# A third layer's low part by an accumulating transfer instead of a subtraction

## The chip, the cores and the metric

One Trainium2 chip, 8 cores, each with an eighth of the batch and no traffic between them. The metric is the device time in microseconds of the slowest core, as the median of several executions. The profile is one execution, on the slowest of its cores (core 2).

## The reference

A compressed interaction network of three layers on `x0` of 512 x 32 x 64 (batch, fields, depth). With `h = x0` at the start, each layer computes

```python
xk = relu(einsum('bhd,bmd,ohm->bod', h, x0, Wk) + bias)   # 128 outputs o
```

The first two layers give their first 64 outputs to the result and hand the other 64 on as `h`; the third gives all 128. The result is the sum over the depth d of what each layer gives, 256 columns per batch row. All is fp32.

## The kernel before

**Tiling.** A core has 64 batch rows times 64 depths, 4096 columns, in 8 tiles of T = 512 columns. In a tile the pairs (h, m) are laid along the 128 partitions in chunks. The second and third layer have 16 chunks each, in four groups q = 0 to 3 of G = 4 chunks; the first has one group of four chunks and a narrow one. For each group DVE multiplies the operand (held in PSUM bank `HP`) with shifted rows of X, 128 x 2048 products at a time; PE multiplies the products by the weights and adds all groups of a layer up in one PSUM bank `ACC`.

**High and low parts.** A chunk is multiplied either whole, as fp32, or split: ACT converts the product to fp32r (`ZH`, line 495), POOL or DVE subtracts it from the product, which gives the low part (`ZL`, lines 453 and 372), and PE makes three fp32r matmuls: high product with high weight (line 649), high with low weight (653), low with high weight (660). The kind of a group (`kind`, line 80) says who does what: "pool" (product in SBUF `ZS`, POOL subtracts), "vector" (product in PSUM `ZP`, DVE subtracts), "mixed" (some chunks whole, line 641, the others split by POOL), "dmix" (the same, by DVE), "plain" (all whole). In the third layer of a tile group 0 is "vector", 1 and 3 are "pool", 2 is "mixed" with three whole chunks and one split. In the last tile, group 2 is "dmix" and group 3 "vector".

**Order.** `GROUPS` (line 55) is written out by hand: step i takes the first layer of tile i, the second of tile i - 1, the third of tile i - 2. PE follows that order group by group, first the matmuls with the high part, then those with the low one. POOL follows it for the groups that it subtracts (`POOL_NO`), DVE and ACT follow lists of their own (lines 394 to 440 and 573 to 627). In the last tile the order of groups is 0, 1, 3, 2. Every engine goes through its instructions in order; semaphores count what is done.

**Slots.** `ZS` and `ZH` have four slots, `ZL` three, used in turn; a producer waits until the slot's former content has been used. DVE waits for the subtraction of the product that held its slot, or for PE's use of its whole chunks; ACT waits for PE's use of the high part and for the subtraction; POOL waits for PE's use of the low part. The two `ACC` banks alternate between layer steps.

**Weights.** The weights of the split chunks are staged in the X buffer's fourth slot (`WS`), from which ACT makes the high part `WH` (line 571) and POOL the low part `WL` (line 439). The remaining whole chunks have their weights in `WF`. SP issues all loads and the transfers that lay out `H`; the load of X for a tile from the fifth on waits for DVE's last product of the tile four before (line 279).

Of the kernel before, what the change touches and what calls it, by code (L numbers as in the profile page):

```python
# [121 lines left out]
SPLIT_NO, SLOT_NO = numbered("pool", "vector", "mixed", "dmix"), numbered("pool", "plain", "mixed", "dmix")  # L124
VECTOR_NO = numbered("vector")
VECTORS, SPLITS, SLOTTED = list(VECTOR_NO), list(SPLIT_NO), list(SLOT_NO)

# [18 lines left out]
def cin_kernel(nc, xrows, xdup, w1, w1t, w2, w3, bias, out):  # L146
# [4 lines left out]
    with ctx:  # L151
# [9 lines left out]

        W1, W1T, W5 = sb("W1", [128, G, OUT]), sb("W1T", [128, G, OUT]), sb("W5", [128, OUT])
        W1H, W1L = sb("W1H", [128, G, OUT], f32r), sb("W1L", [128, G, OUT], f32r)
        WF = {n: sb(f"WF{n}", [128, G * Q - NP[n], OUT]) for n in (1, 2)}
        WH = {n: sb(f"WH{n}", [128, NP[n], OUT], f32r) for n in (1, 2)}
        WL = {n: sb(f"WL{n}", [128, NP[n], OUT], f32r) for n in (1, 2)}
        bias_sb = sb("bias_sb", [128, 3])
# [13 lines left out]
        staged = X[:, 3, :, :].rearrange("p j (g o) -> p (j g) o", g=G)  # L181
        WS = {1: staged[:, 0:NP[1], :], 2: staged[:, NP[1]:NP[1] + NP[2], :]}

# [21 lines left out]
        plain_used = sem("plain_used")  # L205
        high_ready, high_used = sem("high_ready"), sem("high_used")
        low_by_pool, low_by_dve, low_used = sem("low_by_pool"), sem("low_by_dve"), sem("low_used")
        direct_done = [sem("direct_done2"), sem("direct_done3")]
# [14 lines left out]
        def _(sp):  # L223
# [15 lines left out]
            def load_weights(layer, wd):  # L239
                n = NP[layer]  # L240
                sp.dma_start(WS[layer], wd[:, 0:n, :]).then_inc(ws_loaded[layer], 16)
                sp.dma_start(WF[layer][:, :, :], wd[:, n:G * Q, :]).then_inc(wf_loaded[layer], 16)
# [14 lines left out]
            sp.dma_start(W1[:, :, :], w1[:, 0:G, :]).then_inc(w1_loaded, 16)  # L257
            sp.dma_start(W1T[:, :, :], w1t).then_inc(w1_loaded, 16)
            for c in range(FIRST, G):
# [14 lines left out]
            for i in range(2, TILES + 2):  # L274
                t = i + 1
                if live(t) and t > HEADS:
                    load_xd(t)
                    if t >= XSLOTS:
                        sp.wait_ge(product_ready, SLOT_NO[ENDS[t - XSLOTS, 2]] + 1)
                    load_x(t)  # L280
                spread_hidden(i - 2, 1)
                if t == HEADS:
                    load_xd(t)
                    sp.wait_ge(w_low[1], 1)
                    sp.wait_ge(w_low[2], 1)
# [13 lines left out]
        def _(dve):  # L299
# [12 lines left out]
            def product(t, layer, q):  # L312
# [86 lines left out]
            for i in range(2, TILES):  # L399
                product(i, 0, 0)  # L400
                narrow(i)
                product(i - 1, 1, 0)
                product(i - 1, 1, 1)
                product(i - 1, 1, 2)
                sum12(i - 1)
                low(i - 1, 1, 0)
                product(i - 1, 1, 3)
                product(i - 2, 2, 0)
                product(i - 2, 2, 1)
                product(i - 2, 2, 2)  # L410
                low(i - 2, 2, 0)
                product(i - 2, 2, 3)
# [9 lines left out]
            product(t - 1, 2, 2)  # L422
            low(t - 1, 2, 0)
            product(t - 1, 2, 3)
            product(t, 2, 0)
            product(t, 2, 1)
            low(t, 2, 0)
            product(t, 2, 3)
# [6 lines left out]
        @block.gpsimd  # L435
        def _(pool):
            def low_weights(layer):
                pool.wait_ge(w_high[layer], 1)
                nc.gpsimd.tensor_tensor(WL[layer][:, :, :], WS[layer], WH[layer][:, :, :],  # L439
                                        ALU.subtract).then_inc(w_low[layer], 1)  # L440
# [5 lines left out]
            for g in POOL_NO:  # L446
                if g == (2, 0, 0):
                    low_weights(2)
                n, m, c = SPLIT_NO[g], SLOT_NO[g], slice(split_chunks(*g).start, G)
                if n >= LSLOTS:  # L450
                    pool.wait_ge(low_used, n - LSLOTS + 1)
                pool.wait_ge(high_ready, n + 1)
                nc.gpsimd.tensor_tensor(ZL[:, n % LSLOTS, c, :], ZS[:, m % PSLOTS, c, :], ZH[:, n % HSLOTS, c, :],  # L453
                                        ALU.subtract).then_inc(low_by_pool, 1)

        @block.scalar
        def _(act):
            def wait_use(u):

                t, layer, lay = USES[u]  # L460
                if layer == 0:
                    act.wait_ge(narrow_ready, t + 1)
                else:
                    act.wait_ge(product_ready, SLOT_NO[LAST_OF[USES[u]]] + 1)
# [32 lines left out]
            def wait_acc(t, layer):  # L497

                last = ENDS[t, layer]
                if last in SPLIT_NO:  # L500
                    act.wait_ge(low_used, SPLIT_NO[last] + 1)
# [67 lines left out]
            def high_weights(layer):  # L569
                act.wait_ge(ws_loaded[layer], 16)  # L570
                nc.scalar.activation(WH[layer][:, :, :], WS[layer], ACT.Copy).then_inc(w_high[layer], 1)  # L571

# [57 lines left out]
        def _(pe):  # L630
# [14 lines left out]
            def split_high(g, acc, wh, wl, first):  # L645
                n, chunks = SPLIT_NO[g], split_chunks(*g)
                pe.wait_ge(high_ready, n + 1)
                for k, c in enumerate(chunks):
                    nc.tensor.matmul(acc, wh[:, k, :], ZH[:, n % HSLOTS, c, :], start=(first and k == 0), stop=False)  # L649
                if wl is W1L:  # L650
                    pe.wait_ge(w1_low, 1)
                for k, c in enumerate(chunks):
                    last = nc.tensor.matmul(acc, wl[:, k, :], ZH[:, n % HSLOTS, c, :], start=False, stop=False)  # L653
                last.then_inc(high_used, 1)

            def split_low(g, acc, wh, end):
                n, chunks = SPLIT_NO[g], split_chunks(*g)
                wait_low(pe, g)
                for k, c in enumerate(chunks):
                    last = nc.tensor.matmul(acc, wh[:, k, :], ZL[:, n % LSLOTS, c, :],  # L660
                                            start=False, stop=(end and k == len(chunks) - 1))
                last.then_inc(low_used, 1)

            def narrow(t, acc, end):
# [3 lines left out]
            def weights_of(t, layer, q):  # L668

                if layer == 0:  # L670
                    return W1H, W1L
                split = split_chunks(t, layer, q)
                k = ORDER[layer].index(G * q + split.start)
                return WH[layer][:, k:k + len(split), :], WL[layer][:, k:k + len(split), :]

            def first_part(t, layer, q):
# [9 lines left out]
                if g in ((0, 1, 1), (0, 2, 0)):  # L686
                    pe.wait_ge(w_high[layer], 1)
                    pe.wait_ge(w_low[layer], 1)
                if t == 0 and layer and q == MIXED:
                    pe.wait_ge(wf_loaded[layer], 16)  # L690
                chunks = range(split_chunks(*g).start)
                if len(chunks):
                    if layer == 0:
                        w = [W1[:, c, :] for c in chunks]
                    else:
                        places = [ORDER[layer].index(G * q + c) for c in chunks]
                        w = [WS[layer][:, k, :] if k < NP[layer] else WF[layer][:, k - NP[layer], :] for k in places]
                    plain(g, acc, w, chunks, q == 0,
                          layer > 0 and g == ENDS[t, layer] and g not in SPLIT_NO)
                if g in SPLIT_NO:  # L700
                    split_high(g, acc, *weights_of(*g), q == 0)
# [5 lines left out]
            def second_part(t, layer, q):  # L707
                g = t, layer, q
                if g in SPLIT_NO:
                    split_low(g, ACC[BANK[t, layer]][:, :], weights_of(*g)[0], g == ENDS[t, layer])  # L710

# [50 lines left out]
```

## Time and profile before

| | |
|---|---|
| median of 3 executions | 245.24 us (244.88 to 245.48) |
| span of the profiled execution, first to last instruction of core 2 | 241.9 us (the 8 cores: 239.4 to 241.9) |
| PE, DVE, ACT, POOL busy | 227.0, 207.7, 186.6, 202.7 us |
| moved by DMA | 25.72 MB, queue q1 busy 33.9% of 16 engines |

The profiled execution is known by its span; the median stands 3.3 us above it, which holds what lies before the first and after the last instruction. Times in the rows are from the start of the span. A "piece" of the chain of waits is a run of instructions of one line, with its start and length; its times for PE are those at which matmuls end, and stand about 0.16 us behind the starts in the timeline.

### The profile page before, as it was taken

The numbers are of one execution on the slowest core, as the hardware profiler recorded it, in microseconds if no ns is written. First come the engines' busy times: TensorE is split into PE (matmuls) and PEld (weight loads), VectorE is DVE, ScalarE is ACT, GpSimd is POOL, SyncE is SP. The second block draws the span as 40 slices with busy tenths as digits, with TensorE's granted clock in tenths as the row PEclk, the third lists the DMA queues.
The fourth block names the chain that finished last, engine by engine and source line by source line (L and its number), as shares of the span: only waits on it lengthen the run. The fifth ranks groups of instructions, "written<-read, shape, count | busy, mean of one in ns | idle before, by whom it ended". The sixth has DMA issues, their size and how long they took to land.

```text
span 241.9 us, 2499 instructions; the slowest of 8 cores (239.4 to 241.9 us)
## 1 busy us (share of the span) xinstructions
PE 227.0 (94%) x830; PEld 157.9 (65%) x830; DVE 207.7 (86%) x111; ACT 186.6 (77%) x276; POOL 202.7 (84%) x59
## 2 busy tenths in 40 slices
PE   7566899978999999999999999999999999999994
PEld 3212555756678776768677777768677767866871
DVE  0527989999999997999799997999799999966961
ACT  3139758796999699996989699987989698948631
POOL 1206897599999999999999999999999998998700
PEclk9989799999999999999999999999999999999999
DMA  6899990781821265022801183010101010001000
GB/s 147 259 294 369 262 326 10 200 269 45 345 47 23 66 217 173 0 53 88 320 20 43 45 295 98 0 43 0 43 3 45 0 43 3 1 0 45 0 5 5
DMA packets 7277, 25.72 MB, mean 106 GB/s; under 512 B 1632, under 2 KB 2016, under 8 KB 6368
## 3 DMA queue, kind: packets, MB, share of 16 engines
q1 hardware_dynamic: 7264, 25.57, 33.9%
q8 instruction: 6, 0.10, 0.2%
q14 instruction: 7, 0.06, 0.1%
HBM read 21.56 MB, written 0.07 MB: 89 GB/s over the span
## 4 chain that ended last, share of the span: by engine, by line
PE 81%; ACT 5%; issue 4%; DMA 3%; POOL 2%; DVE 2%; SPq 1%; ACTq 0%; DVEq 0%; POOLq 0%
PE ACC L649 21%; PE ACC L653 21%; PE ACC L660 21%; PE ACC L641 16%; DMA W1T<-in_w1t 3%; PE ACC L666 2%; POOL ZL L453 2%; DVE ZS L353 2%; ACT ZH L495 2%; ACT H L528 1%; ACT WH L571 1%; ACT R L545 1%; ACT HP L481 0%; DVE S L387 0%; ACT H L536 0%
## 5 line engine op out<-in xcount | busy, mean ns | idle before, releaser
L453 POOL TENSOR_TENSOR ZL<-ZS,ZH 128x2048 fp32r<-128x2048 f32 (+2 forms) x51 | 193.0, 3819 | 10.0 <-ACT ZH L495 8.9
L353 DVE TENSOR_TENSOR ZS<-HP,X 128x2048 f32<-128x2048 f32 x54 | 122.1, 2284 | 8.0 <-issue 6.3
L495 ACT ACTIVATE ZH<-ZS 128x2048 fp32r<-128x2048 f32 (+2 forms) x52 | 81.3, 1584 | 3.4 <-DVE ZS L353 3.0
L649 PE MATMUL ACC<-ZH,WH 128*128 128x512 f32 x208 | 65.9, 431 | 2.6 <-ACT ZH L495 2.6
L660 PE MATMUL ACC<-ZL,WH 128*128 128x512 f32 x208 | 59.1, 398 | 2.0 <-POOL ZL L453 2.0
L653 PE MATMUL ACC<-ZH,WL 128*128 128x512 f32 x208 | 59.1, 398 | 0.0
L649 PEld LDWEIGHTS ACC<-ZH,WH 128*128 128x128 f32 x208 | 39.5, 190 | 17.6 <-issue 8.0
L660 PEld LDWEIGHTS ACC<-ZL,WH 128*128 128x128 f32 x208 | 38.8, 187 | 12.6 <-POOL ZL L453 2.8
L653 PEld LDWEIGHTS ACC<-ZH,WL 128*128 128x128 f32 x208 | 39.6, 190 | 11.3 <-issue 1.9
L328 DVE TENSOR_TENSOR ZP<-HP,X 128x2048 f32<-128x2048 f32 x16 | 36.7, 2293 | 2.8 <-ACT HP L522 2.3
L372 DVE TENSOR_TENSOR ZL<-ZP,ZH 128x2048 fp32r<-128x2048 f32 x16 | 36.6, 2287 | 2.5 <-ACT ZH L495 2.5
L641 PE MATMUL ACC<-ZS,WF 128*128 128x512 f32 x80 | 36.9, 592 | 0.0
L481 ACT ACTIVATE HP<-H 128x512 f32<-128x512 f32 x30 | 17.9, 596 | 17.6 <-DVE ZS L353 16.5
L495 ACT ACTIVATE ZH<-ZP 128x2048 fp32r<-128x2048 f32 x16 | 29.9, 1871 | 0.1
L641 PEld LDWEIGHTS ACC<-ZS,WF 128*128 128x128 f32 x80 | 15.1, 189 | 12.9 <-issue 11.5
L561 ACT ACTIVATE ACC<-ACC,bias_sb 128x64 f32<-128x64 f32 x56 | 16.2, 295 | 3.0 <-PE ACC L660 2.9
L439 POOL TENSOR_TENSOR WL<-X,WH 128x1792 fp32r<-128x1792 f32 (+1 forms) x2 | 7.7, 3871 | 6.9 <-ACT WH L571 6.9
L533 ACT ACTIVATE H<-ACC,bias_sb 64x512 f32<-64x512 f32 x15 | 10.2, 677 | 3.3 <-PE ACC L666 2.5
L561 ACT ACTIVATION_READ_ACCUMULATOR ACC<-ACC,bias_sb 128x1 f32 x56 | 12.0, 215 | 0.0
L641 PE MATMUL ACC<-ZS,W 128*128 128x512 f32 x16 | 9.0, 715 | 2.8 <-DMA W1T<-in_w1t 2.8
L545 ACT ACTIVATE R<-ACC,bias_sb 64x512 f32<-64x512 f32 x16 | 10.9, 684 | 0.4
L641 PE MATMUL ACC<-ZS,X 128*128 128x512 f32 x16 | 7.3, 596 | 2.8 <-DVE ZS L342 2.8
(36 smaller groups left out, 107.1 us busy)
## 6 DMA issues: line engine op xcount, KB each, us to landing
X<-in_xrows SPq DMA_DIRECT2D x5, 2048.0 KB, 9.0
X<-in_xrows SPq DMA_DIRECT2D x2, 1280.0 KB, 11.6
X<-in_xrows SPq DMA_DIRECT2D x3, 768.0 KB, 11.9
XD<-in_xdup SPq DMA_DIRECT2D x8, 256.0 KB, 2.9
H<-H SPq DMA_DIRECT2D x15, 128.0 KB, 2.3
H<-H SPq DMA_DIRECT2D x30, 64.0 KB, 2.1
X<-in_w SPq DMA_DIRECT2D x1, 896.0 KB, 11.0
X<-in_w SPq DMA_DIRECT2D x1, 832.0 KB, 16.6
```

What stands on the lines that cost most here:

```text
L328: nc.vector.tensor_tensor(ZP[:, :, :], h, x, ALU.mult).then_inc(vector_ready, 1)
L353: nc.vector.tensor_tensor(ZS[:, m % PSLOTS, :, :], h, x, ALU.mult).then_inc(product_ready, 1)
L372: nc.vector.tensor_tensor(ZL[:, n % LSLOTS, c, :], z[:, c, :], ZH[:, n % HSLOTS, c, :], ALU.subtract).then_inc(low_by_dve, 1)
L453: nc.gpsimd.tensor_tensor(ZL[:, n % LSLOTS, c, :], ZS[:, m % PSLOTS, c, :], ZH[:, n % HSLOTS, c, :], ALU.subtract).then_inc(low_by_pool, 1)
L481: nc.scalar.activation(HP[u % BANKS][:, :], src, ACT.Copy).then_inc(operand_copied, 1)
L495: nc.scalar.activation(ZH[:, n % HSLOTS, c, :], src, ACT.Copy).then_inc(high_ready, 1)
L545: nc.scalar.activation(R12[rest, :], acc[rest, :], ACT.Relu, bias=b[rest, :]).then_inc(relu_done[layer], 1)
L561: last = nc.scalar.activation(acc[:, row], acc[:, row], ACT.Relu, bias=b, accum_out=S3[:, BT * t + n:BT * t + n + 1])
L641: last = nc.tensor.matmul(acc, w[n], ZS[:, m % PSLOTS, c, :], start=(first and n == 0), stop=(end and c == G - 1))
L649: nc.tensor.matmul(acc, wh[:, k, :], ZH[:, n % HSLOTS, c, :], start=(first and k == 0), stop=False)
L653: last = nc.tensor.matmul(acc, wl[:, k, :], ZH[:, n % HSLOTS, c, :], start=False, stop=False)
L660: last = nc.tensor.matmul(acc, wh[:, k, :], ZL[:, n % LSLOTS, c, :], start=False, stop=(end and k == len(chunks) - 1))
```

## The change

In the third layer of tiles 0 to 6, group 0 becomes a new kind, "adding", group 1 "vector" in place of "pool", and groups 2 and 3 "pool" with all four chunks split. In tile 7 group 0 is "adding" and the rest stays.

For an "adding" group DVE writes the product to a buffer of its own, `ZD`; ACT converts it with a factor of -1 to fp32r in `ZB`, so that `ZB` is the negated high part; PE multiplies `ZB` by the negated high weights `NH` and the negated low ones `NL` (eight matmuls). When PE has done that, POOL issues a transfer that adds `ZD` onto `ZB` (128 x 2048 elements, 1 MB), after which `ZB` holds the low part; PE multiplies it by `WH` at the end of the tile's third layer (four matmuls). There is one `ZD` and one `ZB`. POOL issues the transfer ahead of its subtraction for the tile's group 2, in tile 7 behind that for group 1.

`ZS` and `ZH` go from four slots to three. The third layer stages 16 chunks of weights instead of 13, with `NH` and `NL` for the first four; the whole weights `WF` stay. `W1T` lies in `ZD` now. The low part that DVE makes in the third layer is that of group 1 instead of group 0; DVE makes none for group 0 of tile 7.

```diff
+NW = {1: 14, 2: 16}
-XSLOTS, PSLOTS, HSLOTS, LSLOTS = 4, 4, 4, 3
+XSLOTS, PSLOTS, HSLOTS, LSLOTS = 4, 3, 3, 3
...
+    if layer == 2 and (t < TILES - 1 or q == 0):
+        return ("adding", "vector", "pool", "pool")[q]
...
+        ZD = sb("ZD", [128, G, T])
+        ZB = sb("ZB", [128, G, T], f32r)
...
+                if g in ADD_NO:
+                    if ADD_NO[g] >= 1:
+                        dve.wait_ge(added, 16 * ADD_NO[g])
+                    nc.vector.tensor_tensor(ZD[:, :, :], h, x, ALU.mult).then_inc(add_product, 1)
+                    return
...
-                low(i - 2, 2, 0)
+                low(i - 2, 2, 1)
...
+            def add(g):
+                pool.wait_ge(add_high_used, ADD_NO[g] + 1)
+                nc.gpsimd.dma_start(ZB[:, :, :].rearrange("p g t -> p (g t)"), ZD[:, :, :].rearrange("p g t -> p (g t)"),
+                                    accum_op=ALU.add).then_inc(added, 16)
...
+                if layer == 2:
+                    nc.gpsimd.tensor_tensor(NL[:, :, :], WH[2][:, 0:G, :], WS[2][:, 0:G, :],
+                                            ALU.subtract).then_inc(w_low[2], 1)
+                    nc.gpsimd.tensor_tensor(WL[2][:, :, :], WS[2][:, G:, :], WH[2][:, G:, :],
+                                            ALU.subtract).then_inc(w_low[2], 1)
+                    return
...
             for g in POOL_NO:
                 if g == (2, 0, 0):
                     low_weights(2)
+                if g[1:] == (2, 2) and (g[0], 2, 0) in ADD_NO:
+                    add((g[0], 2, 0))
...
+                if g == (TILES - 1, 2, 1):
+                    add((TILES - 1, 2, 0))
...
+                if g in ADD_NO:
+                    n = ADD_NO[g]
+                    if n >= 1:
+                        act.wait_ge(added_used, n)
+                    act.wait_ge(add_product, n + 1)
+                    nc.scalar.activation(ZB[:, :, :], ZD[:, :, :], ACT.Copy, scale=-1.0).then_inc(add_high, 1)
+                    return
...
+            def add_high_part(g, acc):
+                n = ADD_NO[g]
+                pe.wait_ge(add_high, n + 1)
+                for k in range(G):
+                    nc.tensor.matmul(acc, NH[:, k, :], ZB[:, k, :], start=(k == 0), stop=False)
+                for k in range(G):
+                    last = nc.tensor.matmul(acc, NL[:, k, :], ZB[:, k, :], start=False, stop=False)
+                last.then_inc(add_high_used, 1)
+
+            def add_low_part(g):
+                n, acc = ADD_NO[g], ACC[BANK[g[:2]]][:, :]
+                pe.wait_ge(added, 16 * (n + 1))
+                for k in range(G):
+                    last = nc.tensor.matmul(acc, WH[2][:, k, :], ZB[:, k, :], start=False, stop=(k == G - 1))
+                last.then_inc(added_used, 1)
...
+                if (t, layer, 0) in ADD_NO and g == ENDS[t, layer]:
+                    add_low_part((t, layer, 0))
```

## Rows read from the trace of the kernel before

**Rows 1.** The page, its first part: busy us and share of the span.
```profile
PE 227.0 (94%) x830; PEld 157.9 (65%) x830; DVE 207.7 (86%) x111; ACT 186.6 (77%) x276; POOL 202.7 (84%) x59
```

**Rows 2.** Busy time by stretch, one period: engines, clock, DMA share, GB/s.
```profile
117.13:143.96 26.83, 26.83 (x106) 19.72 (x106) 25.49 (x14) 23.50 (x37) 26.83 (x8) 1.00 0.33 107
```

**Rows 3.** The chain that ended last: start, length, what.
```profile
137.42 0.93 PE ACC L660 x4
138.35 0.93 PE ACC L649 x4
...
143.96 2.58 PE ACC L641 x6
...
150.02 0.93 PE ACC L649 x4
...
153.67 0.93 PE ACC L649 x4
...
165.18 0.93 PE ACC L649 x4
...
215.19 0.93 PE ACC L649 x4
...
226.85 0.93 PE ACC L649 x4
...
238.29 0.25 PE ACC L660
```

**Rows 4.** Timeline of POOL: start, length, instruction; x2 merges two.
```profile
114.32 5.83 POOL L453 TENSOR_TENSOR ZL<-ZS,ZH 128x512 fp32r<-128x512 f32 x2
115.58 4.57 POOL L453 TENSOR_TENSOR ZL<-ZS,ZH 128x2048 fp32r<-128x2048 f32 x1
...
129.31 2.39 POOL L453 TENSOR_TENSOR ZL<-ZS,ZH 128x1024 fp32r<-128x1024 f32 x1
131.67 4.60 POOL L453 TENSOR_TENSOR ZL<-ZS,ZH 128x2048 fp32r<-128x2048 f32 x1
136.24 4.66 POOL L453 TENSOR_TENSOR ZL<-ZS,ZH 128x2048 fp32r<-128x2048 f32 x1
```

**Rows 5.** The chain where PE last waited for POOL.
```profile
56.63 0.04 issue
56.67 1.20 PE ACC L660 x4
```

**Rows 6.** Timeline of SP's queue: issue of the load of X.
```profile
138.13 0.33 SPq L227 DMA_DIRECT2D X<-in_xrows  x1
```

**Rows 7.** Groups by shape, POOL over one chunk: busy us, mean ns, idle before.
```profile
L453 POOL TENSOR_TENSOR ZL<-ZS,ZH 128x512 fp32r<-128x512 f32 x7 | 9.1, 1306 | 0.0
```

**Rows 8.** Transfers: KB each, median us from issue to landing.
```profile
X<-in_xrows SPq DMA_DIRECT2D x5, 2048.0 KB, 9.0
...
H<-H SPq DMA_DIRECT2D x30, 64.0 KB, 2.1
```

**Rows 9.** Busy time while X's load moves; the last two are DMA share and GB/s.
```profile
140.00:145.90 5.90, 5.90 (x22) 3.96 (x22) 5.29 (x4) 5.88 (x6) 5.90 (x3) 1.00 0.96 353
```

**Rows 10.** Timeline of ACT: conversion of tile 7's first group, third layer.
```profile
221.29 1.88 ACT L495 ACTIVATE ZH<-ZP 128x2048 fp32r<-128x2048 f32 x1
```

**Rows 11.** Timeline of the head: POOL, PE, DVE; in brackets the idle time before.
```profile
32.16 3.76 POOL L439 TENSOR_TENSOR WL<-X,WH 128x1664 fp32r<-128x1664 f32 x1
37.28 4.58 POOL L453 TENSOR_TENSOR ZL<-ZS,ZH 128x2048 fp32r<-128x2048 f32 x1 [1.36 <-ACT ZH L495]
...
36.62 3.59 PE L641 MATMUL ACC<-ZS,X 128*128 128x512 f32 x8
...
37.60 4.48 DVE L353 TENSOR_TENSOR ZS<-HP,X 128x2048 f32<-128x2048 f32 x2
```

**Rows 12.** Timeline near the end: a pass of POOL and DVE beside it.
```profile
219.09 4.58 POOL L453 TENSOR_TENSOR ZL<-ZS,ZH 128x2048 fp32r<-128x2048 f32 x1 [0.67 <-ACT ZH L495]
...
223.27 2.29 DVE L372 TENSOR_TENSOR ZL<-ZP,ZH 128x2048 fp32r<-128x2048 f32 x1 [2.21 <-ACT ZH L495]
```

More of the change, by code:

```diff
@@ L240, in load_weights @@
                 n = NP[layer]
-                sp.dma_start(WS[layer], wd[:, 0:n, :]).then_inc(ws_loaded[layer], 16)
+                sp.dma_start(WS[layer], wd[:, 0:NW[layer], :]).then_inc(ws_loaded[layer], 16)
                 sp.dma_start(WF[layer][:, :, :], wd[:, n:G * Q, :]).then_inc(wf_loaded[layer], 16)
@@ L422, in _ @@
             product(t - 1, 2, 2)
-            low(t - 1, 2, 0)
+            low(t - 1, 2, 1)
             product(t - 1, 2, 3)
@@ L499, in wait_acc @@
                 last = ENDS[t, layer]
-                if last in SPLIT_NO:
+                if (t, layer, 0) in ADD_NO:
+                    act.wait_ge(added_used, ADD_NO[t, layer, 0] + 1)
+                elif last in SPLIT_NO:
                     act.wait_ge(low_used, SPLIT_NO[last] + 1)
@@ L570, in high_weights @@
                 act.wait_ge(ws_loaded[layer], 16)
+                if layer == 2:
+                    nc.scalar.activation(NH[:, :, :], WS[2][:, 0:G, :], ACT.Copy, scale=-1.0).then_inc(w_high[2], 1)
                 nc.scalar.activation(WH[layer][:, :, :], WS[layer], ACT.Copy).then_inc(w_high[layer], 1)
@@ L648, in split_high @@
                 for k, c in enumerate(chunks):
-                    nc.tensor.matmul(acc, wh[:, k, :], ZH[:, n % HSLOTS, c, :], start=(first and k == 0), stop=False)
-                if wl is W1L:
+                    nc.tensor.matmul(acc, wh[k], ZH[:, n % HSLOTS, c, :], start=(first and k == 0), stop=False)
+                if g[1] == 0:
                     pe.wait_ge(w1_low, 1)
                 for k, c in enumerate(chunks):
-                    last = nc.tensor.matmul(acc, wl[:, k, :], ZH[:, n % HSLOTS, c, :], start=False, stop=False)
+                    last = nc.tensor.matmul(acc, wl[k], ZH[:, n % HSLOTS, c, :], start=False, stop=False)
                 last.then_inc(high_used, 1)
@@ L659, in split_low @@
                 for k, c in enumerate(chunks):
-                    last = nc.tensor.matmul(acc, wh[:, k, :], ZL[:, n % LSLOTS, c, :],
+                    last = nc.tensor.matmul(acc, wh[k], ZL[:, n % LSLOTS, c, :],
                                             start=False, stop=(end and k == len(chunks) - 1))
                 last.then_inc(low_used, 1)
+            def add_high_part(g, acc):
[12 more added lines that the diff above has]
+                last.then_inc(added_used, 1)
             def narrow(t, acc, end):
@@ L670, in weights_of @@
                 if layer == 0:
-                    return W1H, W1L
+                    return [W1H[:, k, :] for k in range(G)], [W1L[:, k, :] for k in range(G)]
                 split = split_chunks(t, layer, q)
-                k = ORDER[layer].index(G * q + split.start)
-                return WH[layer][:, k:k + len(split), :], WL[layer][:, k:k + len(split), :]
+                places = [ORDER[layer].index(G * q + c) for c in split]
+                skipped = G if layer == 2 else 0
+                return [WH[layer][:, k, :] for k in places], [WL[layer][:, k - skipped, :] for k in places]
             def first_part(t, layer, q):
@@ L686, in first_part @@
                 if g in ((0, 1, 1), (0, 2, 0)):
-                    pe.wait_ge(w_high[layer], 1)
-                    pe.wait_ge(w_low[layer], 1)
+                    pe.wait_ge(w_high[layer], layer)
+                    pe.wait_ge(w_low[layer], layer)
                 if t == 0 and layer and q == MIXED:
@@ L699, in first_part @@
                           layer > 0 and g == ENDS[t, layer] and g not in SPLIT_NO)
+                if g in ADD_NO:
+                    add_high_part(g, acc)
                 if g in SPLIT_NO:
@@ L709, in second_part @@
                 if g in SPLIT_NO:
-                    split_low(g, ACC[BANK[t, layer]][:, :], weights_of(*g)[0], g == ENDS[t, layer])
+                    split_low(g, ACC[BANK[t, layer]][:, :], weights_of(*g)[0],
+                              g == ENDS[t, layer] and (t, layer, 0) not in ADD_NO)
+                if (t, layer, 0) in ADD_NO and g == ENDS[t, layer]:
+                    add_low_part((t, layer, 0))
             pe.wait_ge(blank, 1)
```

22 lines of the change are left out of this document (14 added, 8 removed).

## The prediction

> **What bounds the kernel now.** I began with the page and its busy shares [rows 1]: PE 94%, DVE 86%, POOL 84%, no engine with room to spare. A share over the whole span hides which engine ends last in the repeating part, so I next cut the span into tile periods [rows 2], of which there are four alike. Each is 26.83 us long, and in each PE and POOL are both busy for all of it; DVE has 25.5 and ACT about 23.5. The chain of waits [rows 3] then says which of the two full engines ends last: from 56.67 us [rows 5] to 238.54 us it is matmuls alone, 26.83 us from one third-layer step to the next (138.35 to 165.18). The reader is to see in it the three prices of a block: four split matmuls 0.93, a whole chunk in full precision 0.86 (six pieces, three chunks, 2.58), so that a split chunk costs 3 x 0.233 = 0.70. The granted clock is 1.00 in these windows, so these are prices of the higher level.
>
> POOL's own order [rows 4] shows how close the second full engine runs. It makes the low parts in the order in which PE uses them; a pass over four chunks starts 4.5 to 4.6 us after the last (136.24 less 131.67 is 4.57), the two-chunk pass 2.36. The pass for the second layer's last group ends at about 136.3, and PE uses it at 137.42 [rows 3]: POOL is about 1.1 us ahead of PE there, and it has no free time in the period in which to gain more. What matters is thus not only POOL's sum of work but any point where it must stand still for PE.
>
> **What the change removes.** Per tile (0 to 6) PE's three whole chunks of the third layer become split ones: 3 x (0.86 - 0.70) = 0.48 us less, 3.4 us in seven tiles. POOL loses its pass over the second group (4.58) and gains three chunks in the third (from the 1.26 between the starts of the one-chunk pass and the next to 4.58); the two together give back 1.26. So POOL's six passes are 5 x 4.58 + 2.36 = 25.26 us. DVE makes as many products and subtractions of the same shape as before (the second group's low part for the first's). ACT's conversion of the third group grows from 0.62 to 1.91, 24.8 in all. Both stay below the period. By sums alone the change would be a gain.
>
> **What it adds: a wait of POOL for PE.** Call T the moment when PE begins the third layer of a tile. The transfer may overwrite its target only after PE's eight matmuls on it, at T + 1.87 (two blocks of 0.93 [rows 3]). The instruction stands in POOL's queue ahead of the low parts of the third and the fourth group of that same tile. POOL goes in order, so both passes, and the next tile's behind them, wait for T + 1.87; before, POOL had started the pass after the second layer's last group 2 us ahead of T. PE needs the third group's low part at T + 1.87 + 2.80 + 1.87 = T + 6.54. POOL gives it at T + 1.87, plus a hop of 0.1 (0.04 from POOL to PE in [rows 5], rounded up), plus the issue d, plus 4.6: at d = 1.2 about T + 7.8. PE stands for 1.2 us, and then for some 1.7 at the fourth group, because a pass of 4.58 feeds only 2.80 of PE's work.
>
> The round closes on itself. POOL issues, makes six passes (25.31 with the end of the last), PE takes up the last one's low part (0.04 + 1.20 after a wait [rows 5]) and does the next tile's eight matmuls (1.87), and only then may POOL issue again. The period is 25.31 + 1.24 + 1.87 + 0.1 + d = 28.5 + d, against 26.83: 1.7 + d more. By PE's own way it comes out the same: T + 1.97 + d, two passes 9.2, the wait's end and four matmuls 1.24, four matmuls on the landed sum 0.93, then the first layer's 3.65 and the second's 11.51 (138.35 to 150.02 to 153.67 to 165.18 [rows 3]). Without a first layer, as between tiles 5, 6 and 7, this second form still holds: 1.97 + d + 9.2 + 1.24 + 0.93 = 13.3 + d to the end of the third layer, against 11.66 before (215.19 to 226.85 [rows 3]). So seven rounds cost 1.65 to 1.7 + d each.
>
> **The issue d.** No row shows a transfer issued by POOL. Nearest below: SP's issue of a 2 MB load, 0.33 [rows 6]. Nearest above: POOL's pass over two chunks, 2.39 [rows 4]; I see no reason for the issue of 128 rows to take longer than work on 128 x 1024 elements. I take 1.2, which is near POOL's pass over one chunk (1.31 [rows 7]), the smallest of its subtractions in the loop. It counts in full, since POOL is on the path. Seven rounds: 7 x (1.7 + 1.2) = 20.3 us; with the ends of d, 14.2 to 28.6. The Trainium skill, "DMA: Bandwidth & Descriptors", Specifications, puts the first byte of a transfer issued by GpSimd at about 1 us, and holds that descriptors are emitted there in software; no row here shows either, and with 1.0 for d the sum below would be 1.6 us less.
>
> **Does the transfer land in time?** PE needs it two passes and a wait's end, 9.2 + 1.2 = 10.4 us, after its issue is over. Its own time, from rows: H's 64 KB take 2.1 us, X's 2 MB 9.0 [rows 8], of which 5.9 are movement at a 0.96 share of the engines [rows 9]. By what it computes this one has two operands of 1 MB and one result: at least one 1 MB's movement, 2.1 + 3.0 = 5.1; if both operands count, 8.1; if the result counts too, 11. I take 8.1: hidden by 2.3 us. If that cover is gone, every us of lateness lengthens the round by as much. The Trainium skill, same page, section "Anatomy of one DMA — SWDGE (gpsimd) path", gives 2.0 us plus the bytes over 436 GB/s, 4.4 us for a plain 1 MiB; by it the landing is never late and the tail below would cost its lower bound.
>
> **Tail.** One buffer ZB serves all tiles, so ACT may convert tile 7's first group only after PE's last matmul on tile 6's sum. Call that U (226.85 before). Before, ACT had this conversion over at 223.17, 3.7 us ahead [rows 10]. Now: conversion to U + 1.96, the second group's conversion to U + 3.87, POOL's pass to U + 8.6; PE's low part to U + 9.84, fourth group 2.80, third 3.28 (2.58 + 0.70): U + 15.9. The last transfer is issued only behind that pass, over at U + 9.8, landed at U + 17.9 with 8.1; last four matmuls 1.24: U + 19.1, against 11.69 before (226.85 to 238.54). That is 7.4 more, 5.2 with a landing of 5.1 (PE's own 15.9 + 0.93), 10.4 with 11.
>
> **Head.** The third layer's first weight transfer grows from 832 to 1024 KB and its high and low parts from 13 to 16 chunks plus a negated copy: POOL's 3.76 become some 4.8 (1.3 for four chunks, 3.5 for twelve, estimates from [rows 7, 11]), and POOL then stands 1.36 anyway [rows 11]. With three slots the product for the second layer's third group waits for PE's use of four whole chunks, over at about 40.2 (36.62 + 3.59), where it had started at about 39.8, half way through DVE's pair of products [rows 11]. I take 0.4 us. In the loop the three slots cost nothing: one slotted product a tile is gone, the first products wait for the same passes as before, and DVE (25.5) and ACT have 3 to 4 us a round; a refused slot would show as DVE idle and PE late.
>
> **Sum.** 0.4 + 20.3 + 7.4 = 28.1 us on the profiled span of 241.9, giving 270.0. The median 245.24 stands 3.3 above that span; I carry the difference over: 273.3, said as 273. All lower bounds: 0.4 + 14.2 + 5.2 = 20 (265); all upper: 0.4 + 28.6 + 11.6 = 41 (286), where 11.6 is the tail with a landing of 11 and d at its upper end.
>
> **Rivals.**
> 1. The transfer lands late and sets the round. For it: X's load of 2 MB is released by DVE's product of the fourth group, which was over at 138.1, at T, in the profile [rows 6]; the add is issued about T + 2 to 3. For tiles 0 to 3 both share the 16 engines, which X alone fills to 0.96 [rows 9]. If the load's 5.9 lie ahead of all of it: 8.1 + 5.9 = 14.0, late by 3.6, four times 14.4: 287. With 11 as well, 300. Against it: fair sharing and a movement of 3 us give 8, hidden. Chance 0.20.
> 2. Not slower: PE's sum decides and the time is 245.2 - 3.4 = 242. This needs POOL to stand still without cost. Place: the six passes; point: the round 28.5 + d must fall to 26.8, which at d = 0.33 wants passes of about 4.2 instead of 4.58. For it: POOL's pass would have to be slowed today by what runs beside it. Against: near the end one pass had DVE idle beside it for 2.2 us and took 4.58 as well [rows 12]. Chance 0.04.
> 3. Slower by less, 247 to 264: the issue is nearly free and PE catches up part of the wait in the first layer, or the change's wait for PE is met earlier than I read. Against: the round's terms are all rows. Chance 0.08.
> The forecast, POOL's round, 265 to 286 with 273 the likeliest: 0.68.
>
> **Numbers.** The range that leaves out no more than 2 in 10 is 261 to 290, which takes in half of rival 1 and little of rival 3. A measurement tells 0.3% (0.7 us) from no change: faster 0.03, same 0.02, slower 0.95.
>
> **What the profile of the changed kernel would show.** POOL idle once a tile, about 3 us, released by PE's low-weight matmul block of the new function, and then a POOL instruction that issues the transfer (d). PE waiting for POOL at the third and the fourth group of the third layer (1.2 to 1.4 and 1.7 us) and hardly elsewhere; periods of about 29.7 us; the third layer's whole chunks gone except in tile 7. Wait for the DMA on PE at the end of the step: none under the forecast, 3 us and more under rival 1. At the end some 2 us of PE waiting for ACT's negated conversion. The forecast is wrong if POOL is not idle ahead of the transfer, if d is outside 0.3 to 2.4, or if DVE's or ACT's slots end the waits.

## The result and the profile after

The changed kernel is slower: 286.7 and 286.3 us against 245.24, a ratio of 1.168 (95% interval 1.164 to 1.172). A time is left out, here and below, where some cores stood at a granted clock of 0.79 to 0.88 while the others did not; experiments 1, 2 and 5 have no time without such cores, so theirs are rough, and what they show is read from rounds on cores at a higher clock.

The profiled execution (286.7 us) has a span of 284.7 us on core 3; the page's first lines and two of its DMA issues, which answer to [rows 1] and [rows 8]:

```profile
span 284.7 us, 2535 instructions; the slowest of 8 cores (280.5 to 284.7 us)
...
PE 236.1 (83%) x851; PEld 163.6 (57%) x851; DVE 206.3 (72%) x110; ACT 197.7 (69%) x277; POOL 201.4 (71%) x61
...
X<-in_xrows SPq DMA_DIRECT2D x5, 2048.0 KB, 12.0
ZB<-ZD POOLq DMA_DIRECT2D x8, 1024.0 KB, 8.9
```

No engine has much more to do, and all of them idle more. POOL's timeline, in the form of [rows 4] (start, duration, engine, line, operation, and in brackets the idle time ahead of it with its releaser):

```profile
96.21 0.88 POOL L453 DMA_DIRECT2D ZB<-ZD  x1 [3.42 <-PE ACC L712]
100.10 25.23 POOL L480 TENSOR_TENSOR ZL<-ZS,ZH 128x2048 fp32r<-128x2048 f32 x6 [3.01 <-ACT ZH L533]
128.75 0.87 POOL L453 DMA_DIRECT2D ZB<-ZD  x1 [3.41 <-PE ACC L712]
132.65 25.25 POOL L480 TENSOR_TENSOR ZL<-ZS,ZH 128x2048 fp32r<-128x2048 f32 x6 [3.03 <-ACT ZH L533]
...
272.99 0.86 POOL L453 DMA_DIRECT2D ZB<-ZD  x1
```

The wait of 3.4 us for PE ahead of the transfer is the forecast one. Behind the transfer stands a second, 2.5 to 3.0 us for ACT's conversion (L533), in every full round: the forecast did not have it. Rounds are 32.54 us (96.21 to 128.75), forecast 29.7, before 26.83 [rows 2]. PE in the same stretch, the third layer of one tile:

```profile
132.54 1.19 PE L691 MATMUL ACC<-ZH,WH 128*128 128x512 f32 x4 [1.31 <-ACT ZH L533]
...
137.26 2.08 PE L702 MATMUL ACC<-ZL,WH 128*128 128x512 f32 x4 [2.59 <-POOL ZL L480]
139.13 1.74 PE L691 MATMUL ACC<-ZH,WH 128*128 128x512 f32 x4
...
141.82 1.19 PE L702 MATMUL ACC<-ZL,WH 128*128 128x512 f32 x4
142.84 1.09 PE L719 MATMUL ACC<-ZB,WH 128*128 128x512 f32 x4
```

PE, too, waits for the conversion (1.31), then 2.59 for the low part that follows from it. The matmuls on the landed sum (L719) wait for nothing. Behind 2.59 us of PE's idling four matmuls take 2.08, where they took 1.19 behind a wait of 2.60 one round earlier: the window below has a granted clock of 0.50 (columns as in [rows 2]).

```profile
137.20:139.20 2.00, 1.94 (x5) 1.56 (x6) 1.89 (x1) 1.91 (x2) 2.00 (x2) 0.50 0.92 393
```

What holds that conversion is read from the chain of waits, followed back from the pass that ends a round (start, length, what):

```profile
104.64 4.59 POOL ZL L480
...
112.21 1.65 DVE ZL L387
...
114.32 2.29 DVE ZS L368
...
117.23 1.61 ACT ZH L533
...
123.57 1.81 ACT ZH L533
...
127.68 2.29 DVE ZS L368
...
130.60 1.64 ACT ZH L533
```

Before, the chain was matmuls alone [rows 3]; now no matmul stands in this stretch. POOL's pass for the third layer's fourth group ends at 109.23. It frees the slot for DVE's product of the next tile's second layer, third group (109.32); then sum, low part and the fourth group's product on DVE; ACT's copy, high part, relu, `ZB` and the copy of XD; the high part of the third layer's second group (123.57). What follows is plainer in the timelines of DVE and ACT:

```profile
125.47 2.29 DVE L387 TENSOR_TENSOR ZL<-ZP,ZH 128x2048 fp32r<-128x2048 f32 x1 [2.28 <-ACT ZH L533]
127.68 4.48 DVE L368 TENSOR_TENSOR ZS<-HP,X 128x2048 f32<-128x2048 f32 x2
```
```profile
123.50 1.87 ACT L533 ACTIVATE ZH<-ZP 128x2048 fp32r<-128x2048 f32 x1
130.06 0.60 ACT L512 ACTIVATE HP<-H 128x512 f32<-128x512 f32 x1 [4.69 <-DVE ZS L368]
130.60 5.50 ACT L533 ACTIVATE ZH<-ZS 128x2048 fp32r<-128x2048 f32 x3
```

DVE stands 2.28 us for the second group's conversion, since its subtraction is now that group's and stands ahead of the fourth group's product. That product frees the operand's bank, so ACT stands 4.69 us ahead of copying the next operand into it, and the third group's conversion, its product finished since 123.2, is queued behind that copy. POOL's passes for the third and fourth group follow and end at 141.77. The round closes: 109.23 to 141.77 is 32.54. I call it the lists' round, since the orders written out for DVE and ACT close it, against POOL's round of the forecast.

Where the 42.8 us of the span went (T and U as in the forecast; before in brackets): head 4.0 (T of tile 0 at 61.70, 57.71); five full rounds 28.2 (162.37, 5 x 26.83); tile 5 to 6 2.8 (25.96, 23.18); tile 6 to U 2.7 (14.38, 11.66); tail 5.0 (16.72, 11.69).

### The profile page after: what moved, and what is told of

Read it like the earlier page. It is cut to its first block, busy times and chain, and to the rows that moved or that the text cites. A ratio compares the mean times of both kernels' runs of the same rounds, so it can differ in the third digit from the quotient of the medians.

```text
span 284.7 us, 2535 instructions; the slowest of 8 cores (280.5 to 284.7 us)
## 1 busy us (share of the span) xinstructions
PE 236.1 (83%) x851; PEld 163.6 (57%) x851; DVE 206.3 (72%) x110; ACT 197.7 (69%) x277; POOL 201.4 (71%) x61
## 3 DMA queue, kind: packets, MB, share of 16 engines
q1 hardware_dynamic: 7264, 25.76, 28.8%
## 4 chain that ended last, share of the span: by engine, by line
issue 27%; ACT 22%; POOL 22%; DVE 13%; DMA 8%; PE 6%; SPq 1%; ACTq 0%; DVEq 0%; POOLq 0%
POOL ZL L480 21%; ACT ZH L533 13%; DVE ZS L368 9%; DMA X<-in_xrows 5%; ACT ZB L521 3%; PE ACC L683 3%; DMA ZD<-in_w1t 3%; DVE ZL L387 2%; ACT HP L512 1%; PE ACC L702 1%; ACT H L576 1%; ACT H L573 1%; DVE S L397 1%; ACT R L585 1%; ACT H L568 1%
## 5 line engine op out<-in xcount | busy, mean ns | idle before, releaser
L480 POOL TENSOR_TENSOR ZL<-ZS,ZH 128x2048 fp32r<-128x2048 f32 (+1 forms) x44 | 184.3, 4254 | 29.8 <-ACT ZH L533 29.8
L368 DVE TENSOR_TENSOR ZS<-HP,X 128x2048 f32<-128x2048 f32 x47 | 106.8, 2284 | 30.0 <-POOL ZL L480 12.4
L533 ACT ACTIVATE ZH<-ZS 128x2048 fp32r<-128x2048 f32 (+2 forms) x45 | 76.8, 1730 | 8.2 <-DVE ZS L368 6.6
L691 PE MATMUL ACC<-ZH,WH 128*128 128x512 f32 x197 | 61.3, 431 | 8.8 <-ACT ZH L533 8.8
L695 PE MATMUL ACC<-ZH,WL 128*128 128x512 f32 x197 | 55.5, 400 | 0.0
L533 ACT ACTIVATE ZH<-ZP 128x2048 fp32r<-128x2048 f32 x15 | 28.2, 1877 | 3.6 <-issue 3.6
L453 POOL DMA_DIRECT2D ZB<-ZD x8 | 7.1, 890 | 25.0 <-PE ACC L712 25.0
L343 DVE TENSOR_TENSOR ZD<-HP,X 128x2048 f32<-128x2048 f32 x8 | 18.3, 2282 | 8.6 <-DMA ZB<-ZD 8.6
L683 PE MATMUL ACC<-ZS,WF 128*128 128x512 f32 x38 | 17.8, 592 | 0.0
L521 ACT ACTIVATE ZB<-ZD 128x2048 fp32r<-128x2048 f32 x8 | 15.3, 1911 | 3.2 <-PE ACC L719 3.2
L601 ACT ACTIVATION_READ_ACCUMULATOR ACC<-ACC,bias_sb 128x1 f32 x56 | 12.2, 218 | 0.0
L710 PE MATMUL ACC<-ZB,NH 128*128 128x512 f32 x32 | 9.6, 424 | 2.1 <-ACT ZB L521 2.1
```

The lines of the kernel that those rows point to most:

```text
L368: nc.vector.tensor_tensor(ZS[:, m % PSLOTS, :, :], h, x, ALU.mult).then_inc(product_ready, 1)
L521: nc.scalar.activation(ZB[:, :, :], ZD[:, :, :], ACT.Copy, scale=-1.0).then_inc(add_high, 1)
L533: nc.scalar.activation(ZH[:, n % HSLOTS, c, :], src, ACT.Copy).then_inc(high_ready, 1)
L601: last = nc.scalar.activation(acc[:, row], acc[:, row], ACT.Relu, bias=b, accum_out=S3[:, BT * t + n:BT * t + n + 1])
L683: last = nc.tensor.matmul(acc, w[n], ZS[:, m % PSLOTS, c, :], start=(first and n == 0), stop=(end and c == G - 1))
L691: nc.tensor.matmul(acc, wh[k], ZH[:, n % HSLOTS, c, :], start=(first and k == 0), stop=False)
```

## The experiments

In the expectations A, where a letter stands, is the forecast's round through POOL's transfer and B the lists' round; B1 says that the slots hold B, B2 that the order of the lists does. The kernel before took 244.6 us beside these runs.

**1. Without the transfer.** The transfer, POOL's wait for PE and PE's wait for the landing are left out, and with them the low part of the first group; DVE's wait for the former sum becomes one for ACT's former conversion.

```diff
-                        dve.wait_ge(added, 16 * ADD_NO[g])
+                        dve.wait_ge(add_high, ADD_NO[g])
...
-                pool.wait_ge(add_high_used, ADD_NO[g] + 1)
-                nc.gpsimd.dma_start(ZB..., ZD..., accum_op=ALU.add).then_inc(added, 16)
+                return
...
-                pe.wait_ge(added, 16 * (n + 1))
```

> The transfer and POOL's wait for PE ahead of it are left out, and PE's wait for the landing with them (the low part of the third layer's first group is thus not made; PE multiplies the negated high part twice). Theory A (the prediction: POOL's round through its wait for PE sets the period): the round is gone, the period falls from 32.53 us to about 26.8, the span from 284.7 by 5 x 5.7 + 2 x 2.8 + some 3 of the tail to about 247. Theory B (another round sets it: POOL's low part of the fourth group, the product that needs its slot, DVE's list, ACT's list up to the conversion of the third group, POOL again; the transfer has no place in it): the period stays at 32.0 to 32.6, POOL's idle time moves as a whole to the wait for ACT's conversion, and the span falls by under 8 us, out of the last two rounds and the tail.

281.7 us, and on core 0 the same rounds, 32.5 us (one of 33.3), POOL now waiting 7.3 us for ACT in one piece:

```profile
129.53 25.21 POOL L478 TENSOR_TENSOR ZL<-ZS,ZH 128x2048 fp32r<-128x2048 f32 x6 [7.28 <-ACT ZH L531]
```

POOL's round does not set the changed kernel's period: without it nothing is gained there.

**2. ACT's conversion first** (run twice, 2a and 2b). ACT's list in one place:

```diff
+                high(i - 2, 2, 2)
                 copy_operand(i, 1, 0)
-                high(i - 2, 2, 2)
```

> ACT converts the third group of the third layer ahead of the copy of the second layer's operand, instead of behind it; nothing else is changed. Theory A: no change, period 32.5 us, span about 285. Theory B: the conversion no longer waits through that copy for DVE's product of the fourth group; it is done some 5 us earlier, that round shortens to about 27.3, and POOL's wait for PE is what is left: 28.5 + 0.87 = 29.4 us a period, span about 285 - 5 x 3.1 = 269.

> The kernel with only ACT's conversion of the third group moved ahead of the operand's copy, once more, for a time with all eight cores undisturbed. POOL's round of 28.5 + 0.87 and the head and tail of the changed kernel: spans of 268 to 272, time 269 to 274. Any rival that gave the changed kernel's 42.8 us to the transfer, the head or the tail leaves it over 280.

The slowest core took 292.9 to 307.7 us in the seven executions, so the expected times of 269 to 274 are not shown. Core 0, at a clock of 1.00 and 0.99, has spans of 267.7 and 269.5 where the changed kernel's core 0 has 281.8, and its POOL no longer waits for ACT:

```profile
118.71 0.87 POOL L453 DMA_DIRECT2D ZB<-ZD  x1 [3.41 <-PE ACC L712]
119.32 25.59 POOL L480 TENSOR_TENSOR ZL<-ZS,ZH 128x2048 fp32r<-128x2048 f32 x6
148.33 0.88 POOL L453 DMA_DIRECT2D ZB<-ZD  x1 [3.42 <-PE ACC L712]
```

The round is 29.62 us: POOL's round, in its forecast size. So are the later full rounds (29.6); the first is 31.2, since PE waits 1.2 us for a sum that lands 12.6 us behind its issue.

**3. DVE's product first.** The other end of the same knot, with ACT's list and the slots as changed:

```diff
+                product(i - 2, 2, 3)
                 low(i - 2, 2, 1)
-                product(i - 2, 2, 3)
```

> DVE's list is changed in one place: the product of the third layer's fourth group stands ahead of the low part of its second group; ACT's list is that of the changed kernel, slots are three each. Round through DVE's and ACT's lists: the product then starts when its slot is free and DVE is (3.2 us ahead of where it starts in the changed kernel, 4.5 us ahead of it by the order alone), the operand's copy into the bank that it frees comes at once, the third group's conversion 4 us earlier, ahead of PE's release of the transfer, and POOL's wait for ACT behind its transfer (3.0 us) goes: period 29.4 to 30.0, PE waiting for POOL 1.2 and 1.5 us, time 266 to 272. If the three slots alone are what holds the round at 32.5, the period stays over 31.5 and the time over 280.

274.1 and 276.8 us, ratio 1.126 (1.103 to 1.150): one instruction moved gives back some 11 us. Core 0, POOL and then DVE and PE:

```profile
89.34 0.88 POOL L453 DMA_DIRECT2D ZB<-ZD  x1 [3.42 <-PE ACC L712]
89.95 25.55 POOL L480 TENSOR_TENSOR ZL<-ZS,ZH 128x2048 fp32r<-128x2048 f32 x6
118.92 0.88 POOL L453 DMA_DIRECT2D ZB<-ZD  x1 [3.42 <-PE ACC L712]
```
```profile
111.08 4.47 DVE L368 TENSOR_TENSOR ZS<-HP,X 128x2048 f32<-128x2048 f32 x2
115.63 2.29 DVE L387 TENSOR_TENSOR ZL<-ZP,ZH 128x2048 fp32r<-128x2048 f32 x1
```
```profile
115.64 1.11 PE L702 MATMUL ACC<-ZL,WH 128*128 128x512 f32 x4
116.59 1.10 PE L710 MATMUL ACC<-ZB,NH 128*128 128x512 f32 x4
117.52 1.10 PE L712 MATMUL ACC<-ZB,NL 128*128 128x512 f32 x4
```

Rounds of 29.6 to 29.7 on cores 0, 3, 4 and 7, as expected, with spans of 265.5 to 267.8; the time is 2 to 5 us over the 266 to 272 expected. Cores 1, 2, 5 and 6, at 271 to 275, have rounds of 31 to 34 among them, where the sum lands up to 12.6 us behind its issue and PE waits for it: the forecast's first rival, on half of the cores.

**4. The slots.** In the kernel before, three for four, of both kinds and of products alone:

```diff
-XSLOTS, PSLOTS, HSLOTS, LSLOTS = 4, 4, 4, 3
+XSLOTS, PSLOTS, HSLOTS, LSLOTS = 4, 3, 3, 3
```

> The kernel before with three slots each for products and high parts instead of four, nothing else. If slots cost nothing in the loop (the prediction's word on them): 245 us, period 26.8. If they count: DVE's third product of the third layer must wait for PE's whole chunks of the second layer's third group, 2.3 us later than now, in a list that has 1.3 us of free time a period: period 27.5 to 29 us, time 250 to 262.

> The kernel before with three product slots, the high parts keep four. If the product slots make the 16 us of the run with three each (DVE waited 17.5 us for PE's whole chunks and 7.9 us for POOL there): 256 to 261 us. If the slots of the high parts make them: 245 to 247 us.

260.6 us with both, 256.4 with three product slots alone, one execution each, against 244.6 to 245.2: 16 and 12 us for an edit that I had costed at nothing. The round is 29.6 us with both and 28.6 to 28.8 with three product slots; POOL stands for ACT ahead of several passes of each:

```profile
120.51 1.30 POOL L453 TENSOR_TENSOR ZL<-ZS,ZH 128x512 fp32r<-128x512 f32 x1 [1.30 <-ACT ZH L495]
122.31 20.70 POOL L453 TENSOR_TENSOR ZL<-ZS,ZH 128x2048 fp32r<-128x2048 f32 x5 [0.51 <-ACT ZH L495]
...
149.31 1.30 POOL L453 TENSOR_TENSOR ZL<-ZS,ZH 128x512 fp32r<-128x512 f32 x1 [1.46 <-ACT ZH L495]
```

In the changed kernel, four product slots, four of each, and four of each with experiment 2's order (room comes from writing low weights over high ones: of the second layer in the first kernel, of both in the other two):

```diff
-XSLOTS, PSLOTS, HSLOTS, LSLOTS = 4, 3, 3, 3
+XSLOTS, PSLOTS, HSLOTS, LSLOTS = 4, 4, 4, 3
```

> The product buffer has four slots again instead of three, all else as in the changed kernel. To make room the second layer's low weights are written over its high ones (so that layer is computed with the low weights in both places) and the first layer's weights lie beside their transposed ones. Theory A: no change. Theory B: the second layer's product of the third group waits for POOL's third low part instead of its fourth, it starts 2.2 us earlier, and the round with it: period about 30.3 us, span about 274.

> The changed kernel with four product slots and four slots of high parts. To make room low weights are written over high ones (the second layer's, and the third's, the negated ones too), so PE multiplies by the low weights where it should by both; the count and shape of all instructions stay. Theory B1 (the second round needs both: with four product slots alone ACT's conversion of the second layer's last group waited for PE's use of the high part three back, 1.5 us): that wait goes, DVE's and ACT's lists move up by 2 us or more, the third group's conversion is done about when POOL has issued the transfer, and POOL's round of 29.4 to 29.8 us is left; span about 268. Theory B2 (slots have no part in it, the order in ACT's queue alone makes the round): the period stays at 32.3.

> Both repairs: ACT's conversion of the third group ahead of the operand's copy, and four slots of products and of high parts. Low weights are written over the high ones, which makes room. If POOL's wait for PE sets the round once ACT's list is repaired, the slots give nothing more: period 29.4 to 29.8 wherever the transfer is in time, 30 to 31 where it lands over 11 us behind its issue, time 266 to 272. If the three slots still hold the round in the kernel with ACT's list alone repaired, it falls below 29.

Product slots alone: 284.8 us, rounds of 32.2 to 32.4 (one of 33.3), a miss. Four of each: 288.5 us, a miss against 268. Slots loosen the lists' round and don't untie it: core 0's first round is still 32.2, its last full one 30.65. Between them the sum is late: PE waits for it three or four times on every core, and the landing's median is 10.1 to 10.8 us. With the order repaired as well (286.5 us, 285.4 to 287.6; expected 266 to 272) it is the same; core 3:

```profile
161.87 0.87 POOL L455 DMA_DIRECT2D ZB<-ZD  x1 [6.12 <-PE ACC L714]
...
193.11 0.87 POOL L455 DMA_DIRECT2D ZB<-ZD  x1 [5.14 <-PE ACC L714]
193.72 25.58 POOL L482 TENSOR_TENSOR ZL<-ZS,ZH 128x2048 fp32r<-128x2048 f32 x6
222.71 0.88 POOL L455 DMA_DIRECT2D ZB<-ZD  x1 [3.41 <-PE ACC L714]
```

29.60 us without a load of X in the round, 31.2 to 34.8 with one. Without the load it is POOL's round, and the slots give nothing more. Why the sum lands later with four slots than with three (medians of 8.8 to 9.4 in the changed kernel) goes with when X's load is issued. That load waits for DVE's product of the third layer's fourth group. In the changed kernel's second to fourth round it is issued 1.2 us behind the sum, and the sum lands in 9.2 to 10.0 us; with four of each it is issued 0.7 to 2.7 us ahead, and the sum lands in 11.7 to 15.8; in the fifth round, which has no load, it lands in 7.0 to 7.2 in all three kernels. SP and POOL in a round of the kernel with both changes (core 3; this sum landed in 12.7 us), then SP in the changed kernel, where POOL's issue is that at 96.21:

```profile
93.74 0.33 SPq L239 DMA_DIRECT2D X<-in_xrows  x1
95.87 0.88 POOL L455 DMA_DIRECT2D ZB<-ZD  x1 [6.22 <-PE ACC L714]
```
```profile
97.45 0.33 SPq L237 DMA_DIRECT2D X<-in_xrows  x1
```

The order of the two issues is not all of it: in the changed kernel's first round the load is 0.9 us behind as well, and the sum lands in 11.8 to 13.2. No run moves X's load alone.

**5. The transfer issued later**, behind POOL's pass for the third group, with experiment 2's order.

```diff
-                if g[1:] == (2, 2) and (g[0], 2, 0) in ADD_NO:
-                    add((g[0], 2, 0))
                 n, m, c = SPLIT_NO[g], ...
                 ...ZL...then_inc(low_by_pool, 1)
+                if g[1:] == (2, 2) and (g[0], 2, 0) in ADD_NO:
+                    add((g[0], 2, 0))
```

> The third group's conversion ahead of the operand's copy, as in the run before, and besides the transfer issued behind POOL's low part of the third group instead of ahead of it. If only POOL's round set the 29.6 us of that run, the period now falls to about 27.8, where DVE's and ACT's lists end. If the landing counts as soon as POOL no longer waits: issue at T + 5.4, landing 8.5 to 8.9 later at T + 14, against T + 10.3 where PE needs it; the period is then 14 + 0.9 + 3.65 + 11.5 = 30 us, with 2 to 4 us of PE waiting for the transfer a tile and more in the four tiles with a load of X.

300.7 us. POOL no longer waits for PE at the transfer, but PE waits for the landing in every round, 24 to 31 us in all on each core, here the slowest (the columns of this view: total, times, longest):

```profile
PE ACC L719 <- DMA ZB<-ZD: 26.6, 7, 7.9
```

What POOL's wait gave back the landing took, and more: with the issue one pass later, 4.6 us, the landing is no longer covered. The rounds with a load of X are 35 to 39 us; the one full round without is 28.5 to 29.8 on seven cores.

**6. A repaired version.** As in 5, with the third layer's conversions early in ACT's list, X's load behind the landing, and tile 7 as before; then the same with four slots of each (low weights over high ones).

```diff
                 copy_operand(i - 1, 1, 1)
                 ...
                 high(i - 1, 1, 3)
+                high(i - 2, 2, 0)
+                high(i - 2, 2, 1)
+                high(i - 2, 2, 2)
                 relu(i, 0)
-                high(i - 2, 2, 0)
                 ...
-                high(i - 2, 2, 1)
                 ...
-                high(i - 2, 2, 2)
...
+                        sp.wait_ge(added, 16 * (ADD_NO[t - XSLOTS, 2, 0] + 1))
```

> Four repairs together: ACT converts the third layer's first three groups before the next relu and copies; the transfer is issued behind POOL's low part of the third group; the load of X waits for the landing; tile 7 is computed as in the kernel before. From the sums: POOL 25.26 + 0.9 = 26.2, PE 26.35, the landing at about T + 11.3 against T + 10.3: a period of 27.3 to 27.6 and a time of 248 to 253 us, within 3 us of the kernel before or slower. If the three slots still bind: 28 us a period or more, over 254.

> The repaired kernel (POOL doesn't wait for PE ahead of its transfer, X's load waits for the landing, the last tile as before) with four slots of products and of high parts; low weights are written over the high ones, which makes room. If what is left in the repaired kernel (28.8 to 29.0 us a round against 26.83) is its three slots, POOL's 0.75 us waits for ACT ahead of each pass go, the round is 26.5 to 27.3, and the time 246 to 252. If it is the transfer's issue and ACT's longer list, the round stays at 28.5 or more and the time over 257.

262.9 to 264.2 us: 23 us better than the changed kernel, and 18 slower than before; rounds of 28.4 to 29.1 on cores 2 and 4, up to 33 on others, where 27.3 to 27.6 was expected. With the load of X held until the sum has landed, the landing is 7.1 us in the median:

```profile
DMA to landing us min/median/max: 7.0/7.1/7.8
```

With four slots the time is no better (267.4 and 270.8 us), but one round is as expected: the full round without a load of X takes 26.3 to 27.5 us on the eight cores, where three slots leave it at 28.5. In the four rounds with one, 28.1 to 28.9 on core 0 and up to 34 on others, POOL stands for ACT ahead of two passes, and ACT for the transfers that lay out `H`. SP issues these right behind X's load, and on core 0 they then land in 7.0 to 7.8 us, against 2.0 to 2.4 in the round without; before it was 2.1 [rows 8]. ACT in a round with the load, and POOL's six passes in the round without, both on core 0:

```profile
131.56 0.60 ACT L516 ACTIVATE HP<-H 128x512 f32<-128x512 f32 x1 [2.47 <-DMA H<-H]
```
```profile
173.74 25.45 POOL L482 TENSOR_TENSOR ZL<-ZS,ZH 128x2048 fp32r<-128x2048 f32 x6
```

So holding X's load back for the sum's sake held back `H` behind it; no run puts `H` first.

No version beat the kernel before.

## Why the prediction was right or wrong

The direction was right, the time (273, range 261 to 290) 13.5 us low against 286.5. That it still lies in the range is in part luck: a round that the forecast gave neither a term nor a rival made some 15 of the 42.8 us. The number alone could not have told it from rival 1, which was priced at 287. Step by step:

- **POOL's round** (28.5 + d). Right as a mechanism: POOL stands 3.4 us for PE's L712 in every round, and where the lists' round is untied (experiments 2 and 3) the period is 29.58 to 29.62, against 28.5 + 0.87 = 29.4. Its pieces in experiment 3: PE's last low part 115.64 to 116.59 (0.95), eight matmuls 1.87, 0.46 until POOL's issue (I had a hop of 0.1), 0.61 until the first pass starts, passes 25.55, a hop of 0.14; in all 29.58.
- **The issue d.** 1.2 was too much: 0.86 to 1.01 us a row, and the next pass starts 0.61 behind its start (0.74 in the first round).
- **The step that failed**: "In the loop the three slots cost nothing: [...] DVE (25.5) and ACT have 3 to 4 us a round". I compared DVE's and ACT's sums with the period and did not follow their order. The low part that DVE makes had moved from the first to the second group, whose conversion ACT makes later; so the fourth group's product, the operand's bank, and the third group's conversion each wait for the one ahead. With three slots tying a product of the next tile to POOL's last pass, this closes a round of 32.5. It cost 28.2 - 5 x 2.57 = 15.4 us in five rounds (2.57: POOL's round of 29.4 less 26.83). Experiments 1, 2, 3 and 4 show it: the transfer taken out changes no round, one instruction moved on either engine gives 29.6, and in the kernel before three slots alone make the round 28.6 to 28.8 (products) or 29.6 (both). My own last sign of error was this one: "if DVE's or ACT's slots end the waits".
- **Rounds without a first layer.** 13.3 + d gives 14.2 for tile 6, measured 14.38; tile 5 to 6 was 2.8 more, forecast 2.9.
- **Tail.** Mechanism right: ACT's conversion waits for U (3.16 us), PE for the conversion (2.09), the last transfer is issued at U + 8.6, as forecast. 5.0 us, not 7.4, since the sum was there 7.2 us behind the start of its issue, where I had 1.2 + 8.1, and the last four matmuls took 0.93, not 1.24. The rows (ACT, then PE):

```profile
264.61 1.91 ACT L521 ACTIVATE ZB<-ZD 128x2048 fp32r<-128x2048 f32 x1 [3.16 <-PE ACC L719]
```
```profile
266.67 1.90 PE L710 MATMUL ACC<-ZB,NH 128*128 128x512 f32 x4 [2.09 <-ACT ZB L521]
...
280.20 1.09 PE L719 MATMUL ACC<-ZB,WH 128*128 128x512 f32 x4
```

- **Head.** 0.4 was too little for the slowest core: 4.0. The eight cores begin the third layer at 57.5 to 61.7, before at 55.3 to 57.7; on core 3 DVE idles 3.1 us for a load of X at 25.8. No run took the head apart, so whether the larger weight transfer or the slots did it stays open.
- **Rival 1, a late sum.** Not in the changed kernel's slowest core, but close: 8.9 us in the median from the start of the issue (forecast 9.3), 12.2 at most, under the 14.1 from the issue to L719. In POOL's round of experiment 2 that cover is 11.2 (118.71 to 129.87), and there and in experiment 3 the sum is late in some rounds, with four slots three to five times on every core.
- **Rivals 2 and 3.** Refuted: POOL's wait was paid in full.

## What to carry to other kernels

A sum of busy time per engine bounds a round from below only. When work moves from one group to another on an in-order engine, write down for each engine what stands behind the moved instruction, and close the loop through the buffers it frees. The lists' round of 32.5 us hid POOL's of 29.6 here, and untying the first laid bare the second and, in rounds with a load of X, the late sum. A big load whose start hangs on another engine's product starts earlier once that engine does: look at which transfers it then meets. An edit that takes away a buffer slot is to be run alone first: here it cost 12 to 16 us in the kernel before.

## What the runs showed of the hardware

- **The accumulating transfer.** 1 MB from SBUF onto SBUF landed in 6.9 us at least and 7.1 in the median with X's load held back (experiment 6). In the changed kernel it landed in 9.2 to 13.2 beside X's 2 MB load, which itself grew from 9.0 [rows 8] to 12.0 in the median. The Trainium skill, "DMA: Bandwidth & Descriptors", section "Anatomy of one DMA — SWDGE (gpsimd) path", gives 2.0 us plus the bytes over 436 GB/s, an estimate of 4.4 for a plain MiB; this accumulating one took 2.5 more at best, and the measurement decides.
- **What the row of the issue is.** POOL's row of 0.87 us ends long before the landing, 7.0 us or more behind the issue's start. The Trainium skill, "Perfetto Trace Analysis", section "DMA Instruction — SWDGE (GPSIMD)", says that the profiled end is that of making the descriptors, not of moving the data; the trace agrees, as far as POOL starts its next pass 0.61 us behind the issue's start (experiment 3), with the landing still 6 us or more off.
- **PE's clock after a wait.** In the kernel with four slots each, core 7, PE waits 1.21, 1.49 and 1.13 us between 135 and 143, the last time for the sum. Over the next 9 us its mean granted clock is 0.67: blocks of four matmuls take 1.91 to 2.08 us up to 148.2, at the lower of the two levels of 1.2 and 2.4 GHz (0.53 to 149.4), and 1.09 again from 150.4 on, at the higher:

```profile
142.93:152.00 9.07, 9.07 (x25) 6.71 (x26) 7.65 (x4) 6.91 (x21) 8.06 (x3) 0.67 0.00 0
152.00:161.89 9.89, 9.89 (x40) 7.32 (x39) 4.77 (x3) 5.18 (x6) 5.62 (x2) 1.00 0.21 55
```

PE was busy all the way in both rows, and needed 18.96 us from the landed sum to the next T where experiment 2's core 0 needed 16.13 at a clock of 1.00. So the stretch at the lower level cost 2.8 us. Not every wait is followed by one: core 0 of the same kernel waited 1.06 us at 104.77 and needed 16.19. What sets the two cases apart is not shown here.
